# The copies of X's diagonal blocks go from VectorE to ScalarE, with a new order within the step

## The chip, the cores and the metric

The kernel runs on the eight cores of one Trainium2 chip. Each core computes one of the eight rows of the batch (256 tokens of 256 features). The metric is the device time of the slowest core, in microseconds. A core has TensorE (PE, matrix products), VectorE (DVE), ScalarE (ACT), GpSimd (POOL) and SyncE (SP, here only a DMA queue), each with an instruction stream of its own; they meet through semaphores.

## The reference, cut to what matters

`x` is normalised, goes through a gated delta-rule attention with 32 value heads, and the result is multiplied by the silu of a mixture of eight experts:

```python
def step(state, inp):                       # over 256 tokens, per head
    q_t, k_t, v_t, b_t, d_t = inp
    state = state * d_t[..., None, None]
    Sk = jnp.einsum('bhi,bhij->bhj', k_t, state)
    delta = (v_t - Sk) * b_t[..., None]
    state = state + jnp.einsum('bhi,bhj->bhij', k_t, delta)
    o = jnp.einsum('bhi,bhij->bhj', q_t, state)
    return (state, o)
...
y = o * jax.nn.silu(zz)
y = y * jax.lax.rsqrt(jnp.mean(y * y, axis=-1, keepdims=True) + 1e-06) * norm_w
...
Ye = _gelu(x @ w1[e] + b1[e]) @ w2[e] + b2[e]        # per expert e, top 2 by a router
...
xn = _layernorm(x, axis=-1)
s = _L0_attn_ref(xn, ...)
g = _silu(_L0_ffn_ref(xn, ...))
x = x + s * g
```

## The kernel before

Every core does all 16 key heads (each with two value heads) of its batch row, and all eight experts for its own 256 tokens; the router is also run for the other cores' tokens, one batch row ("pair") at a time, since an expert counts as active by the whole batch.

The recurrence over tokens is solved in blocks of 128 tokens. Per head the two value heads and the two blocks give four 128x128 triangular matrices A (the tile `M_A` holds A and the masked scores M). Each I + A is inverted in seven levels: TensorE forms the products of a level, VectorE masks them (`mask`, tile `neg_P`, L1070), ScalarE copies the growing inverse back to SBUF as fp16 (`grow`, tile `BT_XT`). After level 5 the two 64x64 blocks on the diagonal of X lie in `BT_XT`; `unfold` copies them into `XT_final` (L1079, L1080), and after level 6 ScalarE's `grow` 6 casts the off-diagonal block beside them (L736). TensorE's `solve` for the head reads `XT_final` at the very start of the next step.

Every weight is used as a sum of a high and a low fp16 part. The high part comes by a casting DMA from the GpSimd queue (`cast_head`, `cast_expert`: w_hi, expert_hi), the low part is a subtraction on GpSimd (`head_lo` in three pieces, `expert_lo` in four). The same splitting is done for hidden activations (`hidden` on ScalarE makes `hidden_hi`, `hidden_lo` on VectorE the rest, L972) and for the attention matrices (`A_lo`, `M_lo`, `cross_lo`, `qk_lo` on GpSimd).

`drive` runs 18 steps. In step s every engine works on head s (lag 0: projection, convolution, squares, similarities), head s-1 (lag 1: matrices, inverse) and head s-2 (lag 2: solve, outputs, projection back), and on half an expert: an even step also holds the product of an expert with its second weight, an odd one the router of a pair (xoT_hi, xoT_lo, router, logits). The order within a step is written out by hand in a function `step` for each engine, and each engine runs its list in that order, waiting on semaphores. Names used below: `y_mean` (L1108) is VectorE's mean of squares of head s-2, GpSimd's `y_rms` (L557) follows it, and `add` (L1121) uses that; `E_strict` (L518) and `k_norm` (L513) are GpSimd's work for head s; `beta_scaled` (L1022) and `end_decay` (L1051) are small VectorE products. SP only issues loads; its order is not changed.

Of the kernel before, what the change touches and what calls it, by code (L numbers as in the profile page):

```python
# [14 lines left out]
P = 128  # L15
# [7 lines left out]
NLEV = 7  # L23
HALF = P // 2
# [24 lines left out]
def build(nc, A, NB, NHK):  # L49
# [10 lines left out]
    with ExitStack() as c:  # L60
# [397 lines left out]
        def _(pool):  # L458
# [117 lines left out]
            def step(s, at_lag):  # L576
                cast_head(s + 2)
                cast_expert(s + 1)
                head_lo(s + 1, 0)
                head_lo(s + 1, 1)  # L580
                expert_lo(s, 0)
                expert_lo(s, 1)
                expert_lo(s, 2)
                expert_lo(s, 3)
                pair_rstd(s)
                at_lag(1, M_lo)
                at_lag(1, w_out)
# [3 lines left out]
                head_lo(s + 1, 2)
                at_lag(2, rms)
                at_lag(0, qk_lo)
                at_lag(0, E_strict)
# [4 lines left out]
        def _(act):  # L599
# [120 lines left out]
            def grow(x, k):  # L720
                if k < NLEV - 2:
                    for w in range(2):
                        ready(act, s_Z[w], x.j * NLEV + k)
                        if k == 1 and w == 0:
                            spare(act, s_XF, x.j)
                        a.copy(XX[(k + 1) % 2][:, 2 * w:2 * w + 2], b_X[:, 2 * w:2 * w + 2, 0:P + HALF]).then_inc(s_X, 1)  # L726
                else:
# [9 lines left out]
                    ins.then_inc(s_X, 2)  # L737

# [39 lines left out]
            def step(s, at_lag):  # L778
                route(s)
                if s == 0:  # L780
                    decays_b()
                at_lag(2, D_hi, 0)
                at_lag(1, A_hi)
                at_lag(0, silu_z)
                at_lag(2, D_lo, 0)
                at_lag(0, newest, 0)
# [3 lines left out]
                at_lag(1, M_hi)  # L790
# [13 lines left out]
                at_lag(0, qk_hi)  # L804
                hidden(s, 1)
                at_lag(1, grow, 4)
                hidden(s, 2)
                at_lag(1, right_side, 0)
                at_lag(1, grow, 5)
                hidden(s, 3)  # L810
                pair_hi(s)
                hidden(s, 4)
                at_lag(0, v_tok)
# [9 lines left out]
        def _(dve):  # L823
# [339 lines left out]
            def step(s, at_lag):  # L1163
                if s == 0:
# [3 lines left out]
                route_part(s, 0)  # L1168
                at_lag(1, matrix_MA)
                route_part(s, 1)  # L1170
                at_lag(2, residual, 0)
                at_lag(1, end_decay)
                at_lag(1, mask, 0)
                at_lag(1, matrix_cross)
                pair_stats(s)
                at_lag(1, mask, 1)
                at_lag(0, conv, 0, 2)
                at_lag(2, right_side_1)
                at_lag(0, conv, 0, 1)
                at_lag(1, mask, 2)  # L1180
                at_lag(0, conv, 0, 0)
                at_lag(0, conv, 1, 2)
                at_lag(1, mask, 3)
# [38 lines left out]
        def _(pe):  # L1222
# [332 lines left out]
            def step(s, at_lag):  # L1555
                at_lag(2, solve, 0)
                at_lag(0, project_z)
                at_lag(2, residual, 0)
                product(s, 0)
                at_lag(1, level_start)  # L1560
                at_lag(2, correct, 0)
                at_lag(0, project_qk)
                at_lag(1, level, 0)
                at_lag(2, cross)
                product(s, 1)
                at_lag(1, level, 1)
                at_lag(0, project_v)
                product(s, 2)
                if s == 0:
                    beta_cols()  # L1570
                at_lag(1, level, 2)
                at_lag(2, solve, 1)
                product(s, 3)
                bias_only(s)
                at_lag(2, residual, 1)
                at_lag(1, level, 3)
                hidden(s, 0)
                counts(s)
                tail_rows(s)
# [3 lines left out]
                at_lag(1, level, 4)  # L1583
# [95 lines left out]
```

## Time and profile before

| | |
|---|---|
| median of 3 runs | 589.36 us (587.62 to 595.1) |
| the profiled execution: its own time | 593.47 us |
| its span on the slowest core (core 3) | 591.7 us |
| busy, share of the span: TensorE | 427.0 us, 72% |
| VectorE | 463.8 us, 78% |
| ScalarE | 342.4 us, 58% |
| GpSimd | 299.9 us, 51% |
| mean granted TensorE clock, core 3 | 0.865 |

The spans of the eight cores lie between 577.1 and 591.7 us. In the profile an instruction counts as busy from its dispatch to its end, so an instruction that was dispatched and then held up shows as a long one; it is found where the mean of a group is far from its shortest.

### The profile page before, as it was taken

The page shows a single profiled execution, that of the slowest core. Times are in us where ns is not written, and L with a number is a line of the kernel's source. Part 1 is how long each engine was busy: PE and PEld are TensorE (multiplying, and loading weights), DVE is VectorE, ACT ScalarE, POOL GpSimd, SP SyncE. Part 2 cuts the span into 40 slices and gives each one's busy share as a digit, 9 for nine tenths or more (in the row PEclk, how much of TensorE's full clock was granted, in tenths as well). Part 3 has the DMA queues.
Part 4 walks back from the last instruction along what each step waited for, and adds up shares of the span by engine and source line. Part 5 has one row for each costly group of instructions (what it writes and reads, how often), then busy time and mean ns, then how long its engine had stood idle before and what let it go on. Part 6 is the DMA issues. An engine that isn't in the chain of part 4 may idle for free. (4 is left out here: it accounts for less than half of the span.)

```text
span 591.7 us, 11887 instructions; the slowest of 8 cores (577.1 to 591.7 us)
## 1 busy us (share of the span) xinstructions
PE 427.0 (72%) x4122; PEld 350.1 (59%) x4122; DVE 463.8 (78%) x891; ACT 342.4 (58%) x712; POOL 299.9 (51%) x300
## 2 busy tenths in 40 slices
PE   2474669494994859586794949868594959958865
PEld 1353548383883738465683738647493848847744
DVE  2758968989688987889588986889679895879643
ACT  2854738384583917566383936748274855849522
POOL 3674734747164753837156572637347480625300
PEclk9957859898797979979697988979698897989986
DMA  8998460918145371706126170524307130000000
GB/s 177 215 265 198 154 89 29 203 29 201 32 144 83 126 122 28 194 22 204 40 57 173 34 217 11 181 52 164 79 28 205 53 101 10 19 1 2 2 2 18
DMA packets 19467, 58.61 MB, mean 99 GB/s; under 512 B 2312, under 2 KB 6864, under 8 KB 17360
## 3 DMA queue, kind: packets, MB, share of 16 engines
q1 hardware_dynamic: 14800, 43.16, 23.4%
q0 software_dynamic: 4608, 14.68, 15.8%
q8 instruction: 34, 0.56, 0.4%
q14 instruction: 25, 0.20, 0.1%
HBM read 72.21 MB, written 0.31 MB: 123 GB/s over the span
## 5 line engine op out<-in xcount | busy, mean ns | idle before, releaser
L1070 DVE TENSOR_TENSOR neg_P<-inv_B,level_masks 128x512 f16<-128x512 f32 (+1 forms) x112 | 72.4, 647 | 24.3 <-PE inv_BT_XT L1436 10.7
L1079 DVE COPY XT_final<-BT_XT 64x256 f16<-64x256 f16 x16 | 90.2, 5637 | 0.0
L538 POOL TENSOR_TENSOR M_lo<-M_A,M_hi 128x512 f16<-128x512 f32 x16 | 18.5, 1158 | 126.4 <-ACT M_hi L713 126.4
L726 ACT CAST BT_XT<-inv_BT_XT 128x384 f16<-128x384 f32 x160 | 68.9, 486 | 9.7 <-PE inv_BT_XT L1438 8.4
L496 POOL TENSOR_TENSOR expert_lo<-expert_raw,expert_hi 128x512 f16<-128x512 f32 x64 | 71.7, 1148 | 0.9 <-DMA expert_hi<-in_wffn 0.9
L485 POOL TENSOR_TENSOR w_lo<-w_raw,w_hi 128x512 f16<-128x512 f32 x48 | 54.8, 1159 | 10.1 <-DMA w_raw<-in_wattn 5.0
L972 DVE TENSOR_TENSOR hidden_lo<-hidden,hidden_hi 128x256 f16<-128x256 f32 x64 | 48.6, 761 | 2.4 <-ACT hidden_hi L652 2.4
L1000 DVE SCALAR_TENSOR_TENSOR conv<-v_ps,conv_w,conv 128x255 f32<-128x255 f32 (+2 forms) x96 | 41.5, 473 | 1.9 <-ACT conv L670 1.9
L753 ACT CAST D_hi<-solve_ps 128x256 f16<-128x256 f32 x32 | 12.2, 382 | 52.9 <-PE solve_ps L1457 52.9
L1457 PE MATMUL solve_ps<-R_hi,XT_final 128*128 128x128 f16 x64 | 10.2, 250 | 44.9 <-DVE XT_final L1080 43.0
L557 POOL TENSOR_TENSOR y_rms<-y_mean_sq_eps,minus_half 128x4 f32<-128x4 f32 x16 | 16.1, 1008 | 51.8 <-DVE y_mean_sq_eps L1108 51.8
L1000 DVE SCALAR_TENSOR_TENSOR conv<-qk_ps,conv_w,conv 128x255 f32<-128x255 f32 (+2 forms) x96 | 41.4, 473 | 0.1
L1236 PE MATMUL expert_ps<-xoT_hi,rw1h 128*128 128x256 f16 x14 | 4.3, 408 | 48.7 <-DVE xoT_lo L856 48.7
L611 ACT ACTIVATE router_hidden<-expert_ps 128x256 f32<-128x256 f32 x8 | 3.1, 385 | 61.8 <-PE expert_ps L1236 61.8
L1516 PE MATMUL z_out_ps<-w_out_scaled,yT 128*128 128x256 f32 x128 | 35.8, 404 | 4.0 <-DVE attn_sum L1121 3.3
L1429 PE MATMUL inv_B<-neg_P,BT_XT 128*128 128x128 f16 (+1 forms) x320 | 30.4, 215 | 11.0 <-DVE neg_P L1070 11.0
L1314 PE MATMUL expert_ps<-expert_hi,hidden_hi 128*128 128x256 f16 x128 | 36.0, 282 | 0.0
L1314 PE MATMUL expert_ps<-expert_lo,hidden_hi 128*128 128x256 f16 x128 | 35.9, 280 | 0.0
L1314 PE MATMUL expert_ps<-expert_hi,hidden_lo 128*128 128x256 f16 x128 | 35.6, 278 | 0.0
L649 ACT ACTIVATE hidden<-expert_ps,b 128x256 f32<-128x256 f32 x64 | 30.6, 477 | 8.4 <-PE expert_ps L1298 6.4
L1298 PE MATMUL expert_ps<-xT_hi,expert_hi 128*128 128x256 f16 x128 | 25.4, 281 | 13.4 <-POOL expert_lo L496 8.0
L1457 PEld LDWEIGHTS solve_ps<-R_hi,XT_final 128*128 128x128 f16 x64 | 6.3, 121 | 47.2 <-issue 45.9
(289 smaller groups left out, 1532.9 us busy)
## 6 DMA issues: line engine op xcount, KB each, us to landing
expert_raw<-in_wffn SPq DMA_DIRECT2D x16, 1024.0 KB, 8.0
w_raw<-in_wattn SPq DMA_DIRECT2D x16, 768.0 KB, 5.2
expert_hi<-in_wffn POOLq DMA_DIRECT2D x16, 512.0 KB, 9.3
w_hi<-in_wattn POOLq DMA_DIRECT2D x16, 384.0 KB, 7.3
decay_rows<-decay_scratch SPq DMA_DIRECT2D x16, 256.0 KB, 9.2
w_out_raw<-in_wattn SPq DMA_DIRECT2D x16, 256.0 KB, 3.9
gin_rows<-gin_scratch SPq DMA_DIRECT2D x16, 128.0 KB, 2.9
x_other<-in_x SPq DMA_DIRECT2D x7, 256.0 KB, 8.1
```

What stands on the lines that cost most here:

```text
L485: g.tensor_tensor(wl[:, h % HRING, cols], wraw[:, h % HRAW, cols], wh[:, h % HRING, cols], ALU.subtract).then_inc(s_wlo, 1)
L496: g.tensor_tensor(el[:, u % ERING, cols], eraw[:, u % ERAW, cols], eh[:, u % ERING, cols], ALU.subtract).then_inc(s_elo, 1)
L649: a.activation(g32[:, n % 2], hid_ps, ACT.Gelu, bias=b1[:, n:n + 1]).then_inc(s_g32, 1)
L726: a.copy(XX[(k + 1) % 2][:, 2 * w:2 * w + 2], b_X[:, 2 * w:2 * w + 2, 0:P + HALF]).then_inc(s_X, 1)
L972: v.tensor_tensor(gl[:, n % IC], g32[:, n % 2], gh[:, n % IC], ALU.subtract).then_inc(s_gl, 1)
L1000: ins = v.scalar_tensor_tensor(cv[:, m, old:], raw_ps[half][:, m % 2 * T:(m % 2 + 1) * T - old], cw[:, n:n + 1], cv[:, m, old:], ALU.mult, ...
L1070: v.tensor_tensor(nP[:, :, 0:wd], b_B[:, :, 0:wd], nmask[:, k:k + 1, 0:wd].to_broadcast([P, 4, wd]), ALU.mult).then_inc(s_nP, 1)
L1079: v.tensor_copy(XF[x.p][0:HALF, :, 0:HALF], done[0:HALF, :, P:])
L1298: last = mm(hid_ps, w[:, slot, kk * I + k * P:kk * I + (k + 1) * P], x[:, kk, :], start=(m == 0 and kk == 0), stop=(m == 2 and kk == KH - 1))
L1314: last = mm(eout[:, t, :], x[:, k, t * P:(t + 1) * P], w[:, slot, k * H:(k + 1) * H], start=(k == 0 and m == 0 and t == 0), stop=(k == IC ...
L1429: last = mm(b_B[:, u, 0:wd], left, nP[:, u, 0:wd], start=False, stop=(k == NLEV - 2), skip_group_check=True)
L1516: last = mm(rows(b_z)[:, ch, :], yT[x.p][:, w, ch * P:(ch + 1) * P], wos[:, x.p, w * H:(w + 1) * H], start=True, stop=True)
```

## The change

Four things are edited. `unfold` leaves VectorE and is written, with the same waits and the same two copies, for ScalarE. The wait of `grow` on `s_XF` (the copies of the head before must have read `BT_XT`) goes, since reader and writer are now on one engine. `unfold` stands in ScalarE's list behind `right_side` 0. And the hand-written order in `step` is set anew on all four engines; nothing else is added or removed. The core of the diff:

```diff
@@ -721,8 +721,6 @@
                     for w in range(2):
                         ready(act, s_Z[w], x.j * NLEV + k)
-                        if k == 1 and w == 0:
-                            spare(act, s_XF, x.j)
                         a.copy(XX[(k + 1) % 2][:, 2 * w:2 * w + 2], b_X[:, 2 * w:2 * w + 2, 0:P + HALF]).then_inc(s_X, 1)
@@ -736,6 +734,15 @@
+            def unfold(x):
+                act.wait_ge(s_X, 2 * (x.j * NLEV + NLEV - 1))
+                spare(act, s_dd[1], x.j, 2)
+                if x.j == 0:
+                    act.wait_ge(s_cst, 8)
+                done = XX[(NLEV - 1) % 2]
+                a.copy(XF[x.p][0:HALF, :, 0:HALF], done[0:HALF, :, P:])
+                a.copy(XF[x.p][HALF:P, :, HALF:], done[HALF:P, :, P:]).then_inc(s_XF, 1)
@@ -1070,15 +1078,6 @@
-            def unfold(x):
-                dve.wait_ge(s_X, 2 * (x.j * NLEV + NLEV - 1))
-                spare(dve, s_dd[1], x.j, 2)
-                if x.j == 0:
-                    dve.wait_ge(s_cst, 8)
-                done = XX[(NLEV - 1) % 2]
-                v.tensor_copy(XF[x.p][0:HALF, :, 0:HALF], done[0:HALF, :, P:])
-                v.tensor_copy(XF[x.p][HALF:P, :, HALF:], done[HALF:P, :, P:]).then_inc(s_XF, 1)
...
@@ -576,22 +576,22 @@
                 cast_head(s + 2)
                 cast_expert(s + 1)
+                at_lag(1, w_out)
+                expert_lo(s, 0)
+                expert_lo(s, 1)
...
@@ -1555,42 +1553,42 @@
                 hidden(s, 5)
+                at_lag(1, level, 5)
                 pair_transposes(s)
```

VectorE, from `y_mean` in step 2 (an even one) to the first products of step 3; before:

```order
L1108 SCALAR_TENSOR_TENSOR y_mean_sq_eps<-z_out_ps,q_eps 128x4
L1070 TENSOR_TENSOR neg_P<-inv_B,level_masks 128x512
L1012 RECIPROCAL k_inverse_square_sum<-qk_square_sums 128x2
L1014 TENSOR_SCALAR q_eps<-qk_square_sums 128x2
L972 TENSOR_TENSOR hidden_lo<-hidden,hidden_hi 128x256
L1121 SCALAR_TENSOR_TENSOR attn_sum<-z_out_ps,y_rms,attn_sum 128x256 x2
L972 TENSOR_TENSOR hidden_lo<-hidden,hidden_hi 128x256
L1070 TENSOR_TENSOR neg_P<-inv_B,level_masks 128x4x64
L1079 COPY XT_final<-BT_XT 64x4x64
L1080 COPY XT_final<-BT_XT 64x4x64
L1022 TENSOR_TENSOR beta_scaled<-gin_beta_cols,k_inverse_square_sum 128x4
L1121 SCALAR_TENSOR_TENSOR attn_sum<-z_out_ps,y_rms,attn_sum 128x256 x2
```

The same place in the changed kernel, whose lines are numbered anew:

```order
L1107 SCALAR_TENSOR_TENSOR y_mean_sq_eps<-z_out_ps,q_eps 128x4
L980 TENSOR_TENSOR hidden_lo<-hidden,hidden_hi 128x256
L1078 TENSOR_TENSOR neg_P<-inv_B,level_masks 128x512
L1030 TENSOR_TENSOR beta_scaled<-gin_beta_cols,k_inverse_square_sum 128x4
L1120 SCALAR_TENSOR_TENSOR attn_sum<-z_out_ps,y_rms,attn_sum 128x256 x2
L980 TENSOR_TENSOR hidden_lo<-hidden,hidden_hi 128x256
L1078 TENSOR_TENSOR neg_P<-inv_B,level_masks 128x4x64
L980 TENSOR_TENSOR hidden_lo<-hidden,hidden_hi 128x256
L1120 SCALAR_TENSOR_TENSOR attn_sum<-z_out_ps,y_rms,attn_sum 128x256 x2
L1051 SCALAR_TENSOR_TENSOR M_A<-qk_ps,beta_scaled,E_incl_strict 128x256 x4
```

The two copies are gone, the last `hidden_lo` stands ahead of the second `add`, and `beta_scaled` stands ahead of the first.

GpSimd, from `y_rms` of one step to the middle of the next; before:

```order
L557 TENSOR_TENSOR y_rms<-y_mean_sq_eps,minus_half 128x4
L525 TENSOR_TENSOR qkT<-conv_silu,qkT 128x2x2x128
L518 TENSOR_TENSOR E_incl_strict<-E_incl_strict,small_inputs 128x512
L465 DMA w_hi<-in_wattn 128x1536
L476 DMA expert_hi<-in_wffn 128x2048
L485 TENSOR_TENSOR w_lo<-w_raw,w_hi 128x512 x2
L496 TENSOR_TENSOR expert_lo<-expert_raw,expert_hi 128x512 x4
L538 TENSOR_TENSOR M_lo<-M_A,M_hi 128x512
L552 TENSOR_SCALAR w_out_scaled<-w_out_raw,norm_w 128x512
L532 TENSOR_TENSOR A_lo<-M_A,A_hi 128x512
L544 TENSOR_TENSOR cross_lo<-M_A_cross,cross_hi 128x512
```

The same stretch in the changed kernel:

```order
L557 TENSOR_TENSOR y_rms<-y_mean_sq_eps,minus_half 128x4
L518 TENSOR_TENSOR E_incl_strict<-E_incl_strict,small_inputs 128x512
L513 TENSOR_TENSOR k_norm<-qk_square_sums,plus_half 128x2
L465 DMA w_hi<-in_wattn 128x1536
L476 DMA expert_hi<-in_wffn 128x2048
L552 TENSOR_SCALAR w_out_scaled<-w_out_raw,norm_w 128x512
L496 TENSOR_TENSOR expert_lo<-expert_raw,expert_hi 128x512 x2
L538 TENSOR_TENSOR M_lo<-M_A,M_hi 128x512
L496 TENSOR_TENSOR expert_lo<-expert_raw,expert_hi 128x512 x2
L485 TENSOR_TENSOR w_lo<-w_raw,w_hi 128x512 x3
L532 TENSOR_TENSOR A_lo<-M_A,A_hi 128x512
L544 TENSOR_TENSOR cross_lo<-M_A_cross,cross_hi 128x512
```

Behind the two DMA issues stand three instructions in place of six before the one that waits for ScalarE's M_hi; `w_lo` and half of `expert_lo` have moved behind `M_lo`, `qkT` (qk_lo) ahead of `y_rms`, and `k_norm` to the end of the step.

## Rows read from the trace of the kernel before

**Rows 1.** Groups by line: line, engine, operation, count | busy us, mean ns | idle before

```profile
L1079 DVE COPY XT_final<-BT_XT 64x256 f16<-64x256 f16 x16 | 90.2, 5637 | 0.0
```

**Rows 2.** Instructions of tile XT_final: count, ns min/median/max, first and last start

```profile
L1079 DVE COPY XT_final<-BT_XT x16: 204/7374/7384, 79.0 to 567.5; 64x256 f16<-64x256 f16 x16
...
L736 ACT CAST XT_final<-inv_BT_XT x16: 366/366/367, 82.2 to 568.9; 64x256 f16<-64x256 f32 x16
```

**Rows 3.** Timeline, VectorE, end of an even step: start us, us, instruction [idle before <-releaser]

```profile
308.94 0.16 DVE L1108 SCALAR_TENSOR_TENSOR y_mean_sq_eps<-z_out_ps,q_eps 128x4 f32<-128x4 f32 x1 [0.52 <-PE z_out_ps L1506]
...
311.34 1.49 DVE L972 TENSOR_TENSOR hidden_lo<-hidden,hidden_hi 128x256 f16<-128x256 f32 x1
...
313.09 7.38 DVE L1079 COPY XT_final<-BT_XT 64x256 f16<-64x256 f16 x1
...
321.93 1.65 DVE L1043 SCALAR_TENSOR_TENSOR M_A<-qk_ps,beta_scaled,E_incl_strict 128x256 f32<-128x256 f32 x4
```

**Rows 4.** Timeline, GpSimd, the same even step

```profile
297.39 1.16 POOL L538 TENSOR_TENSOR M_lo<-M_A,M_hi 128x512 f16<-128x512 f32 x1 [14.08 <-ACT M_hi L713]
298.54 1.57 POOL L552 TENSOR_SCALAR w_out_scaled<-w_out_raw,norm_w 128x512 f32<-128x512 f32 x1
...
305.16 0.73 POOL L513 TENSOR_TENSOR k_norm<-qk_square_sums,plus_half 128x2 f32<-128x2 f32 x1 [2.81 <-DVE qk_square_sums L1007]
...
309.18 1.01 POOL L557 TENSOR_TENSOR y_rms<-y_mean_sq_eps,minus_half 128x4 f32<-128x4 f32 x1 [2.16 <-DVE y_mean_sq_eps L1108]
...
311.29 1.26 POOL L518 TENSOR_TENSOR E_incl_strict<-E_incl_strict,small_inputs 128x512 f32<-128x512 f32 x1
312.50 0.65 POOL L465 DMA_DIRECT2D w_hi<-in_wattn  x1
...
313.69 2.27 POOL L485 TENSOR_TENSOR w_lo<-w_raw,w_hi 128x512 f16<-128x512 f32 x2
315.91 4.47 POOL L496 TENSOR_TENSOR expert_lo<-expert_raw,expert_hi 128x512 f16<-128x512 f32 x4
```

**Rows 5.** Timeline, TensorE and then ScalarE, the same even step

```profile
310.34 0.28 PE L1429 MATMUL inv_B<-neg_P,BT_XT 128*128 128x64 f16 x4
...
310.57 0.38 PE L1298 MATMUL expert_ps<-xT_hi,expert_hi 128*128 128x256 f16 x2
...
311.57 1.10 PE L1516 MATMUL z_out_ps<-w_out_scaled,yT 128*128 128x256 f32 x4 [0.17 <-DVE attn_sum L1121]
...
311.43 0.48 ACT L649 ACTIVATE hidden<-expert_ps,b 128x256 f32<-128x256 f32 x1
312.00 0.41 ACT L652 CAST hidden_hi<-hidden 128x256 f16<-128x256 f32 x1
...
313.73 0.37 ACT L736 CAST XT_final<-inv_BT_XT 64x256 f16<-64x256 f32 x1 [0.84 <-PE inv_BT_XT L1442]
```

**Rows 6.** Timeline, the odd step ahead of it: ScalarE's xoT_hi, then VectorE

```profile
275.59 0.59 ACT L606 CAST xoT_hi<-expert_ps 128x512 f16<-128x512 f32 x1 [0.25 <-PE expert_ps L1230]
...
283.66 0.69 DVE L856 TENSOR_TENSOR xoT_lo<-expert_ps,xoT_hi 128x512 f16<-128x512 f32 x1
...
287.98 1.66 DVE L1043 SCALAR_TENSOR_TENSOR M_A<-qk_ps,beta_scaled,E_incl_strict 128x256 f32<-128x256 f32 x4
```

**Rows 7.** Timeline, a late step with no DMA issue: GpSimd, then VectorE

```profile
517.04 4.66 POOL L496 TENSOR_TENSOR expert_lo<-expert_raw,expert_hi 128x512 f16<-128x512 f32 x4
...
517.62 0.84 DVE L1079 COPY XT_final<-BT_XT 64x256 f16<-64x256 f16 x1
```

**Rows 8.** Timeline, ends of the first two steps: GpSimd's k_norm, then VectorE

```profile
34.92 1.58 POOL L513 TENSOR_TENSOR k_norm<-qk_square_sums,plus_half 128x2 f32<-128x2 f32 x1 [3.29 <-DVE qk_square_sums L1007]
...
40.35 7.61 DVE L1022 TENSOR_TENSOR beta_scaled<-gin_beta_cols,k_inverse_square_sum 128x4 f32<-128x4 f32 x1
...
70.59 8.17 DVE L972 TENSOR_TENSOR hidden_lo<-hidden,hidden_hi 128x256 f16<-128x256 f32 x2
```

**Rows 9.** A stretch at a step's start: us, busy by engine, granted clock, DMA share

```profile
253.40:256.10 2.70, 2.52 (x13) 1.75 (x13) 1.94 (x6) 0.81 (x3) 0.00 (x0) 0.50 0.00 0
```

More of the change, by code:

```diff
@@ L578, in step @@
                 cast_expert(s + 1)
+                at_lag(1, w_out)
+                expert_lo(s, 0)
+                expert_lo(s, 1)
+                pair_rstd(s)
+                at_lag(1, M_lo)
+                expert_lo(s, 2)
+                expert_lo(s, 3)
                 head_lo(s + 1, 0)
                 head_lo(s + 1, 1)
[L581 to L587, printed above, removed]
+                head_lo(s + 1, 2)
                 at_lag(1, A_lo)
                 at_lag(1, cross_lo)
+                at_lag(0, qk_lo)
+                at_lag(2, rms)
+                at_lag(0, E_strict)
                 at_lag(0, k_norm)
[L591 to L594, printed above, removed]
             drive(step)
@@ L779, in step @@
                 route(s)
+                at_lag(2, D_hi, 0)
                 if s == 0:
                     decays_b()
-                at_lag(2, D_hi, 0)
                 at_lag(1, A_hi)
                 at_lag(0, silu_z)
+                at_lag(1, M_hi)
+                at_lag(0, newest, 0)
                 at_lag(2, D_lo, 0)
-                at_lag(0, newest, 0)
                 at_lag(1, grow, 0)
@@ L789, in step @@
                 gelu_b1(s, 0)
-                at_lag(1, M_hi)
                 at_lag(1, grow, 1)
@@ L807, in step @@
                 hidden(s, 2)
+                hidden(s, 3)
+                at_lag(1, grow, 5)
+                pair_hi(s)
                 at_lag(1, right_side, 0)
-                at_lag(1, grow, 5)
-                hidden(s, 3)
-                pair_hi(s)
+                at_lag(1, unfold)
                 hidden(s, 4)
-                at_lag(0, v_tok)
                 hidden(s, 5)
@@ L1163, in step @@
             def step(s, at_lag):
+                route_part(s, 0)
+                at_lag(1, matrix_MA)
+                pair_stats(s)
+                route_part(s, 1)
+                at_lag(1, end_decay)
+                at_lag(2, residual, 0)
+                at_lag(1, mask, 0)
                 if s == 0:
@@ L1178, in step @@
                 at_lag(2, right_side_1)
+                at_lag(1, mask, 2)
                 at_lag(0, conv, 0, 1)
-                at_lag(1, mask, 2)
                 at_lag(0, conv, 0, 0)
+                at_lag(1, mask, 3)
                 at_lag(0, conv, 1, 2)
-                at_lag(1, mask, 3)
                 bias_sum(s)
@@ L1574, in step @@
                 bias_only(s)
+                at_lag(1, level, 3)
                 at_lag(2, residual, 1)
-                at_lag(1, level, 3)
+                counts(s)
+                if s == 0:
+                    beta_cols()
+                tail_rows(s)
                 hidden(s, 0)
-                counts(s)
-                tail_rows(s)
                 at_lag(2, correct, 1)
@@ L1589, in step @@
                 at_lag(2, out, 0)
-                at_lag(1, level, 5)
                 hidden(s, 3)
```

47 lines of the change are left out of this document (19 added, 28 removed).

## The prediction

> **What bounds the kernel now.** I read the groups of instructions by line first. VectorE's first copy of a diagonal block, 64x256 f16, stands there 16 times with 90.2 us, 5.6 us each [rows 1]. The tile's own list shows that this is no work: the shortest took 0.20 us, the median 7.37 us; ScalarE's cast of the same size into the same tile took 0.37 us every time [rows 2]. The timeline of one step tells what the copy waits for. Call T the start of y_mean (L1108), here 308.94. The copy starts at T+4.15, lasts 7.38 and ends at 320.47 [rows 3]; GpSimd's run of work that began with the weight DMAs at 312.50 ends with the last expert_lo at 320.38 [rows 4]. So a VectorE instruction that comes while GpSimd issues these DMAs gets its operands only when GpSimd runs dry. It isn't the copy as such: at the end of the first two steps a 128x4 product (7.61 us) and a hidden_lo (two of them 8.17 us) were caught in the same place [rows 8]. Nor does every run of GpSimd work do it: where no DMA stood right ahead, four expert_lo ran 4.66 us and the copy, coming in their midst, took 0.84 us [rows 7].
>
> What the wait holds up: M_A of the next head, the first link of the inverse's chain, starts at 321.93, T+13.0 [rows 3]. ScalarE casts the last quarter of X at 313.73 and then has nothing [rows 5]; TensorE stands until `solve`, and at its start the granted clock is 0.50, the lower level of 1.2 GHz [rows 9]. In the steps with a router pair (odd s) xoT_lo, the router and its logits come behind the copy too, and M_A 4.32 behind xoT_lo [rows 6]. Twelve copies wait like this, so with the two early catches 14 step ends of 18 are bound by it.
>
> **The change part by part.** *The copies.* VectorE loses 32 instructions; ScalarE gets 32. Their price there is bounded by the cast of the same size, 0.37 us [rows 2], and below by 0.20, what VectorE's free copy took; I take 0.37. They stand behind hidden 3 and right_side, ahead of the last cast, in a stretch where ScalarE has nothing from 314.1 on [rows 5], and cost nothing; without that cover 0.74 a step. ScalarE's cast never varied by more than 1 ns, GpSimd busy or not [rows 2], so I expect no wait there.
>
> *GpSimd's order.* From y_mean on it now runs y_rms, E_strict, k_norm, the two DMA issues, w_out, two expert_lo, and then waits for M_hi of the next step. By rows 4: y_rms starts at T+0.24 and takes 1.01, E_strict 1.26, k_norm 0.73; so the DMAs start at T+3.24, end 1.19 later (312.50 to 313.69), and w_out (1.57) and two of the four expert_lo (2.24) end the run at T+8.2. The run behind a DMA is now 3.8 us long where it was 6.7 (313.69 to 320.38) [rows 4]. M_lo, the other expert_lo, three w_lo and A_lo, cross_lo, qk_lo follow M_hi some 12 us in one piece with no DMA ahead; they must be done by the next y_mean. M_lo started 9.4 us behind M_A (297.39 [rows 4] and 287.98 [rows 6]); M_hi is cast earlier now, and 12 us more leave nothing late for a y_mean 21 us behind M_A (308.94 less 287.98).
>
> *VectorE's order.* Behind y_mean come hidden_lo 1, mask 5, beta_scaled, add 0, hidden_lo 2, mask 6, hidden_lo 3, add 1, M_A. All that were seen caught read from SBUF alone [rows 1, 8]; here these are the hidden_lo and beta_scaled. hidden_lo 2 came at 311.34 [rows 3], T+2.4, when E_strict now ends: it passes. hidden_lo 3 waits for ScalarE: TensorE may start hidden 3 where the level's products stood, at 310.34 instead of 310.57; to the gelu it takes 0.86, from gelu to the end of the cast 0.98 [rows 5]; so hidden_lo 3 comes at T+3.28. That is a dead heat with the DMAs at T+3.24. One row tips it: k_norm, 0.73 when alone [rows 4], took 1.58 at the end of step 0, where VectorE's scan, which reads from SBUF alone, ran across it [rows 8]. hidden_lo 2 runs across k_norm's start by 0.3 to 0.4, and so puts the DMAs off by some 0.1 to 0.2, to T+3.4. I take hidden_lo 3 as just ahead.
>
> *The sum when nothing is caught.* Even s: add 1 follows TensorE's out 1 (311.57, 1.10 long [rows 5]) at T+3.75, M_A at T+4.6 in place of T+13.0: 8.4 saved. Behind it the stats and end_decay can still meet the rest of GpSimd's run (M_A takes 1.65 and ends at T+6.3, the run at T+8.2): 0 to 1.9 lost, I take 1.0. That leaves 7.4. Odd s: xoT_hi is cast at 275.59, 0.59 long [rows 6], now a little earlier as hidden 3 is; xoT_lo starts at 276.05 in place of 283.66, and M_A still 4.32 behind it: 7.6 saved. Six pairs of steps: 6 x 15.0 = 90. At the ends of steps 0 and 1 y_rms isn't there yet and I let the catch stay, 5.0 long (1.19 + 3.8) in place of 7.6 and 7.8: 5. The step at 517 loses short waits: 3. Together 98 of the 593.5 us of the profiled execution (span 591.7, 1.8 around it): 495.5. That execution lies 4.1 above the median of 589.36, so I forecast **491 us**.
>
> *What I put at nothing.* TensorE's clock: z_out's products fill 2.5 us at 0.50 [rows 9], and at the upper level (2.4 GHz) would fill half of it. If TensorE no longer stops for long, up to 1.2 us a step come back; but ScalarE now casts M_hi ahead of the newest tap, so the chain gains less: 0 to 14 us, taken as 0. Of the rest of the order (levels and products on TensorE, convolutions on VectorE) the same instructions stand between M_A and y_mean; x_other moves ahead of yT by two instructions, in odd steps alone.
>
> *A rule.* By the rows a caught instruction waits through several GpSimd instructions [rows 3, 4]. The Trainium skill (SBUF — State Buffer, section on the two separate sides) says that VectorE, in a two-port mode or with two SBUF inputs, and GpSimd share a port pair that is locked for a whole instruction, and that ScalarE has its own. The trace agrees on who waits; on how long it agrees only at 517 us. By that rule a catch would cost one instruction; its price is a rival below.
>
> **The rivals.**
> - *hidden_lo 3 comes just behind the DMA issue.* It then stands from T+3.3 to T+8.2, as the product and the hidden_lo [rows 8] did. In even steps it (0.35) and add 1 (0.8) then put M_A at T+9.35 in place of T+13.0; in odd steps it comes 4.9 late, of which xoT_lo had 0.5 to spare: 276.05 becomes 280.45 against 283.66. Saved are 3.65 and 3.2: 6 x 6.85 + 8 = 49, so 544.5, and 540 by the median. Were hidden_lo 2 caught already, mask 6 too would come late: 0.7 a step more, 548. For it speaks a margin of about 0.1 us, against it k_norm's delay.
> - *The catch lasts one instruction, or falls in some steps only.* One GpSimd instruction is at most 1.57 [rows 4]: 12 x 1.57 = 19 over my sum, 510; half the steps caught gives 515. This is also what the Trainium skill's rule would give.
> - *Slower.* GpSimd's long piece behind M_lo holds VectorE instructions through all of it as the run behind the DMA does. It is 12 us a step; what decides is a wait above 8.2 us a step, 98/12. x_other or the scan would have to fall into its first quarter: a wait of 9.5 gives 491 + 12 x 9.5 = 605. Against it: the copy at 517 was let in after one instruction [rows 7], and x_other stands 13 us behind M_A.
> - *The change does not do what it says*: ScalarE's copies wait like VectorE's did. Then the time stays near 589. ScalarE's constant 0.37 [rows 2] speaks against it.
>
> **How the numbers follow.** Nothing caught 0.45, hidden_lo caught 0.33, between the two 0.14, no gain 0.04, slower 0.04. The likeliest is 491 by itself, from 471 (no loss behind M_A: 6; the clock: 14) to 500. The catch is too near to be left out, so the range goes from 470 to 548 and leaves out less than 2 in 10. About 2% is what a measurement can tell from no change here: faster by more 0.92, within 0.04, slower 0.04.
>
> **What would show it.** The copies stand on ScalarE with about 0.37 us. hidden_lo's longest is near 0.4 to 1.5 us if I am right, 4 to 5 us if the first rival is; in that case its start lies behind w_hi's DMA issue. M_A starts some 5 us behind y_mean in even steps, or 9. TensorE's clock at a step's start stands above 0.50. What would make me wrong: another VectorE instruction that reads from SBUF alone and comes in the 1.2 us of the DMA issues, or `solve` waiting for ScalarE's copies.

## The result, and the profile after

| | before | after |
|---|---|---|
| median | 589.74 us (587.62 to 595.1, 4 runs) | 478.25 us (476.36 to 506.38, 4 runs) |
| profiled execution | 593.47 us, span 591.7 | 479.31 us, span 477.4 |
| TensorE / VectorE busy | 427.0 / 463.8 us | 401.6 / 361.6 us |
| ScalarE / GpSimd busy | 342.4 / 299.9 us | 349.4 / 303.8 us |
| mean granted clock, core 3 | 0.865 | 0.918 |

The ratio is 0.809, 95% interval 0.799 to 0.819; two executions after (506.38 and 477.19 us), in which one die's cores had a lower granted clock than the other's, are left out of it. Forecast were 491 us and 470 to 548.

T is again the start of y_mean in a step. The copies now, by the list of the tile XT_final, and hidden_lo by its own list (count, ns min/median/max):

```profile
L743 ACT COPY XT_final<-BT_XT x16: 390/392/393, 79.8 to 448.6; 64x256 f16<-64x256 f16 x16
L744 ACT COPY XT_final<-BT_XT x16: 401/402/402, 80.2 to 449.0; 64x256 f16<-64x256 f16 x16
...
L980 DVE TENSOR_TENSOR hidden_lo<-hidden,hidden_hi x64: 407/426/3276, 36.2 to 427.5; 128x256 f16<-128x256 f32 x64
```

ScalarE's copies never wait: shortest and longest lie within 3 ns, where VectorE's took 0.20 to 7.38 us [rows 2]. Of 64 hidden_lo one is held for long, at the end of step 1. VectorE's timeline at the end of an even step (T=106.23), and from T=128.97 of the odd one behind it, to be set beside rows 3 and 6:

```profile
106.23 0.16 DVE L1107 SCALAR_TENSOR_TENSOR y_mean_sq_eps<-z_out_ps,q_eps 128x4 f32<-128x4 f32 x1
...
109.58 0.41 DVE L980 TENSOR_TENSOR hidden_lo<-hidden,hidden_hi 128x256 f16<-128x256 f32 x1
...
110.84 1.65 DVE L1051 SCALAR_TENSOR_TENSOR M_A<-qk_ps,beta_scaled,E_incl_strict 128x256 f32<-128x256 f32 x4
...
113.35 1.55 DVE L1059 TENSOR_TENSOR end_decay_scaled<-E_incl_strict,beta_scaled 128x2 f32<-128x2 f32 x1
...
128.97 0.16 DVE L1107 SCALAR_TENSOR_TENSOR y_mean_sq_eps<-z_out_ps,q_eps 128x4 f32<-128x4 f32 x1
...
133.14 0.69 DVE L864 TENSOR_TENSOR xoT_lo<-expert_ps,xoT_hi 128x512 f16<-128x512 f32 x1 [0.41 <-ACT xoT_hi L606]
...
136.15 1.66 DVE L1051 SCALAR_TENSOR_TENSOR M_A<-qk_ps,beta_scaled,E_incl_strict 128x256 f32<-128x256 f32 x4
```

And GpSimd's in that even step, beside rows 4:

```profile
109.01 0.88 POOL L513 TENSOR_TENSOR k_norm<-qk_square_sums,plus_half 128x2 f32<-128x2 f32 x1
109.85 0.64 POOL L465 DMA_DIRECT2D w_hi<-in_wattn  x1
...
111.05 1.59 POOL L552 TENSOR_SCALAR w_out_scaled<-w_out_raw,norm_w 128x512 f32<-128x512 f32 x1
112.60 2.27 POOL L496 TENSOR_TENSOR expert_lo<-expert_raw,expert_hi 128x512 f16<-128x512 f32 x2
```

In the kernel before, y_mean of the odd step of rows 6 starts here:

```profile
271.88 0.16 DVE L1108 SCALAR_TENSOR_TENSOR y_mean_sq_eps<-z_out_ps,q_eps 128x4 f32<-128x4 f32 x1
```

M_A follows y_mean by 4.61 us (before 12.99 [rows 3]) and in the odd step by 7.18 (before 287.98 less 271.88, 16.10). hidden_lo 3 comes at T+3.35, 0.27 ahead of the DMA issues at T+3.62. end_decay meets the rest of GpSimd's run and takes 1.55 us; its shortest in this kernel is 0.15.

### The profile page after: what moved, and what is told of

It reads as the page before. It is cut to its first block, busy times and chain, and to the rows that moved or that the text cites. A ratio compares the mean times of both kernels' runs of the same rounds, so it can differ in the third digit from the quotient of the medians.

```text
span 477.4 us, 11873 instructions; the slowest of 8 cores (459.9 to 477.4 us)
## 1 busy us (share of the span) xinstructions
PE 401.6 (84%) x4122; PEld 334.2 (70%) x4122; DVE 361.6 (76%) x859; ACT 349.4 (73%) x744; POOL 303.8 (64%) x300
## 4 chain that ended last, share of the span: by engine, by line
PE 40%; DVE 27%; ACT 11%; issue 11%; DMA 7%; POOL 2%; SPq 1%; DVEq 0%; ACTq 0%; POOLq 0%
DVE conv L1008 9%; PE z_out_ps L1514 7%; DVE neg_P L1078 6%; PE expert_ps L1296 5%; PE expert_ps L1312 5%; DMA x_other<-in_x 4%; ACT L649 4%; PE z_out_ps L1504 3%; ACT hidden L649 2%; DVE attn_sum L1120 2%; PE z_out_ps L1339 2%; DVE end_decay_scaled L1059 2%; DVE M_A L1051 2%; PE qk_ps L1339 2%; ACT y_squares L770 2%
## 5 line engine op out<-in xcount | busy, mean ns | idle before, releaser
L557 POOL TENSOR_TENSOR y_rms<-y_mean_sq_eps,minus_half 128x4 f32<-128x4 f32 x16 | 20.1, 1257 | 88.7 <-DVE y_mean_sq_eps L1107 88.7
L1514 PE MATMUL z_out_ps<-w_out_scaled,yT 128*128 128x256 f32 x128 | 36.9, 414 | 3.8 <-DVE attn_sum L1120 2.2
L980 DVE TENSOR_TENSOR hidden_lo<-hidden,hidden_hi 128x256 f16<-128x256 f32 x64 | 33.9, 530 | 6.4 <-ACT hidden_hi L652 5.3
L1312 PE MATMUL expert_ps<-expert_hi,hidden_hi 128*128 128x256 f16 x128 | 35.0, 274 | 0.0
L1120 DVE SCALAR_TENSOR_TENSOR attn_sum<-z_out_ps,y_rms,attn_sum 128x256 f32<-128x256 f32 x62 | 27.1, 478 | 9.8 <-PE z_out_ps L1514 9.4
L1436 PE MATMUL inv_BT_XT<-BT_XT,neg_P 128*128 128x192 f16 x256 | 31.9, 248 | 0.0
L1427 PEld LDWEIGHTS inv_B<-neg_P,BT_XT 128*128 128x128 f16 x320 | 21.7, 99 | 13.5 <-DVE neg_P L1078 12.1
L652 ACT CAST hidden_hi<-hidden 128x256 f16<-128x256 f32 x64 | 25.9, 405 | 5.1
L1514 PEld LDWEIGHTS z_out_ps<-w_out_scaled,yT 128*128 128x128 f32 x128 | 23.3, 202 | 7.9 <-issue 5.7
L1051 DVE SCALAR_TENSOR_TENSOR M_A<-qk_ps,beta_scaled,E_incl_strict 128x256 f32<-128x256 f32 x64 | 26.5, 476 | 1.1
```

Source lines behind the costliest of these rows:

```text
L1051: ins = v.scalar_tensor_tensor(AM[:, w, ch], sims[:, ch], bp[:, ch, w:w + 1], EE[:, :, 2 * w + ch, :], ALU.mult, ALU.mult)
L1120: ins = v.scalar_tensor_tensor(acca[:, ch, :], rows(b_z)[:, ch, :], yr[x.p][:, ch, w:w + 1], (accf if last else acca)[:, ch, :], ALU.mult, ...
L1312: last = mm(eout[:, t, :], x[:, k, t * P:(t + 1) * P], w[:, slot, k * H:(k + 1) * H], start=(k == 0 and m == 0 and t == 0), stop=(k == IC ...
L1427: last = mm(b_B[:, u, 0:wd], left, nP[:, u, 0:wd], start=False, stop=(k == NLEV - 2), skip_group_check=True)
L1514: last = mm(rows(b_z)[:, ch, :], yT[x.p][:, w, ch * P:(ch + 1) * P], wos[:, x.p, w * H:(w + 1) * H], start=True, stop=True)
```

## The experiments

Twelve kernels; "ratio" is against the kernel before, run on the same chip. Not all of the twelve ran on one chip, and the median of the kernel before was 589.7 to 594.0 us in these sessions, so a difference of a few us between two of them says little.

### The copies alone: e1_copies_alone

```diff
 ScalarE, step:    at_lag(1, grow, 5)
+                  at_lag(1, unfold)
 VectorE, step:    at_lag(1, mask, 6)
-                  at_lag(1, unfold)
```

> The kernel before, with the two copies of the diagonal blocks on ScalarE (behind the fifth grow, and without grow's wait on the copies) and every other instruction in its old place. My theory (a VectorE instruction that reads from SBUF alone and comes while GpSimd issues the weight DMAs stands until GpSimd's run is over): the place of the copies at T+4.15 falls to beta_scaled, which reads from SBUF alone too. In even steps it comes in the DMA issues and stands some 7 us; in odd steps it comes behind xoT_lo, just after the issues, and either stands too or waits for one w_lo. 550 to 592 us, beta_scaled's longest above 6 us. Rival (the copies as such are what waits; with them the wait is gone): 12 times 7.4 us less, 490 to 505 us, beta_scaled near 0.15 us throughout. Rival (the gain is the new order's alone): 585 to 592 us with nothing long on VectorE.

575.35 us, ratio 0.967 (0.959 to 0.975). The copies took 0.40 us each on ScalarE, and on VectorE beta_scaled stood in their place. First beta_scaled in an odd and in an even step, then GpSimd in that odd step:

```profile
269.80 5.62 DVE L1030 TENSOR_TENSOR beta_scaled<-gin_beta_cols,k_inverse_square_sum 128x4 f32<-128x4 f32 x1
...
301.93 7.32 DVE L1030 TENSOR_TENSOR beta_scaled<-gin_beta_cols,k_inverse_square_sum 128x4 f32<-128x4 f32 x1
```

```profile
268.70 2.29 POOL L485 TENSOR_TENSOR w_lo<-w_raw,w_hi 128x512 f16<-128x512 f32 x2
270.93 4.47 POOL L496 TENSOR_TENSOR expert_lo<-expert_raw,expert_hi 128x512 f16<-128x512 f32 x4
```

The move named in the change is worth 3% by itself: the hold passes to the next instruction that can be held. In the odd step beta_scaled came 1.1 us after the issues were over, amid w_lo, and stood to the run's end at 275.40 (270.93 and 4.47) all the same. So the run behind a DMA issue also holds an instruction that comes late into it.

### The order alone: e2_order_alone

```diff
 the changed kernel, VectorE, step:
                   at_lag(1, mask, 6)
+                  at_lag(1, unfold)
                   hidden_lo(s, 3)
```

> The changed kernel's order on all engines, with the two copies on VectorE, between mask 6 and hidden_lo 3 (and grow's wait on them back). My theory: the first copy comes at about T+3.35, ahead of the DMA issues at T+3.6, and passes; the second copy or hidden_lo 3, some 0.2 to 0.4 later, comes in them and stands to the end of GpSimd's run at about T+7.5. Each of the 12 steps with a full run loses 3.3 to 3.8 us: 510 to 528 us. Rival (the copies matter only by their own 0.4 us of work): 478 to 485 us. Rival (a copy on VectorE waits 7.4 us wherever it stands): above 550 us.

486.89 us, ratio 0.820 (0.813 to 0.827): nearest to the first rival's 478 to 485, but outside all three ranges. Both copies passed in some 0.22 us each, and hidden_lo 3, half a microsecond into the DMA issues, took 0.85 in the even step and 0.42 in the odd one (VectorE in both, then GpSimd in the even one):

```profile
160.80 0.85 DVE L972 TENSOR_TENSOR hidden_lo<-hidden,hidden_hi 128x256 f16<-128x256 f32 x1
...
184.12 0.42 DVE L972 TENSOR_TENSOR hidden_lo<-hidden,hidden_hi 128x256 f16<-128x256 f32 x1
```

```profile
160.32 0.64 POOL L465 DMA_DIRECT2D w_hi<-in_wattn  x1
...
161.52 1.59 POOL L552 TENSOR_SCALAR w_out_scaled<-w_out_raw,norm_w 128x512 f32<-128x512 f32 x1
```

So the order does nearly all, and with it the copies' place is worth little: 8.6 us by the times (486.89 less 478.25), 0.011 by the ratios, whose intervals overlap. And arriving in the DMA issues isn't enough to be held to the end of GpSimd's run, on which the prediction was built. The two lengths of hidden_lo become plain with f1 and f2.

### The margin: e4_k_norm_first

```diff
+                at_lag(0, k_norm)
                 at_lag(2, rms)
                 at_lag(0, E_strict)
-                at_lag(0, k_norm)
```

> The changed kernel with k_norm put ahead of y_rms on GpSimd, where it is done while GpSimd waits for y_mean. So the DMA issues start about 0.85 us earlier, at T+2.75 in place of T+3.6, and end at T+3.95. hidden_lo 3, which comes at T+3.35, falls into them. My theory (the margin of the changed kernel was 0.27 us): hidden_lo 3 stands to the end of GpSimd's run, about 4 us, and the 12 steps lose 3.5 to 4 us each: 515 to 528 us, hidden_lo's longest near 4 to 4.5 us. Rival (a caught instruction waits for one GpSimd instruction): 478 to 498 us, hidden_lo's longest below 1.7 us.

476.05 us, ratio 0.802 (0.796 to 0.808). hidden_lo 3 came in the midst of the issues and passed (VectorE, then GpSimd; the last row is from the odd step behind):

```profile
157.45 0.43 DVE L980 TENSOR_TENSOR hidden_lo<-hidden,hidden_hi 128x256 f16<-128x256 f32 x1
```

```profile
156.84 0.64 POOL L465 DMA_DIRECT2D w_hi<-in_wattn  x1
...
158.07 1.57 POOL L552 TENSOR_SCALAR w_out_scaled<-w_out_raw,norm_w 128x512 f32<-128x512 f32 x1
...
180.96 1.57 POOL L552 TENSOR_SCALAR w_out_scaled<-w_out_raw,norm_w 128x512 f32<-128x512 f32 x1 [0.69 <-PE z_out_ps L1514]
```

My theory of the dead heat fell. What stands behind the issues here is w_out, which waits for TensorE's second `out`; in the kernel before it was w_lo, free to run [rows 4]. That gave a new theory and the next two runs.

### What stands behind the issues: f1_w_out_behind, f2_waits_left

```diff
 f1:             cast_expert(s + 1)
-                at_lag(1, w_out)
                 expert_lo(s, 0)
                 expert_lo(s, 1)
+                at_lag(1, w_out)
 f2, on top:     cast_expert(s + 1)
+                at_lag(1, w_out_waits)      # w_out's three wait_ge, no work
                 expert_lo(s, 0)
```

> The kernel of the run e4_k_norm_first (k_norm ahead of y_rms), in which w_out is also put behind the two expert_lo. There hidden_lo 3 came 0.6 us into the DMA issues and passed in 0.43 us. What stood behind the issues was w_out, which waits for TensorE's second out and so could not start before T+3.9; in the kernel before it was w_lo, which waits for nothing. Now an expert_lo that waits for nothing stands there. New theory (a free GpSimd instruction behind the issues holds VectorE from the issue on; one that still waits for a semaphore does not): hidden_lo 3 stands from T+3.35 to the end of the run at T+7.8, 4 to 4.5 us, and the time is 510 to 525 us. Rival (a fp32 tensor_tensor of two SBUF inputs is let through while DMAs are issued, whatever follows): 474 to 480 us, hidden_lo at 0.4 us.

> The kernel of the run f1_w_out_behind, in which only w_out's waits on semaphores (for TensorE's second out, among them) are left at the old place, ahead of the two expert_lo. The instruction behind the DMA issues is the same expert_lo as there, but it can't start before TensorE has ended out, at about T+3.9. New theory (what counts is that the instruction behind the issues still waits): hidden_lo 3 passes as with w_out, 0.4 to 0.9 us, and the time is 474 to 480 us. Rival (what counts is the kind of instruction, tensor_tensor or tensor_scalar): hidden_lo stands 4 us or more, 510 to 525 us.

f1: 513.52 us, ratio 0.867 (0.860 to 0.874). VectorE and GpSimd at the end of an even step (T=160.62), and the first DMA issue there with its KB and the us from issue to landing:

```profile
163.95 3.15 DVE L980 TENSOR_TENSOR hidden_lo<-hidden,hidden_hi 128x256 f16<-128x256 f32 x1
```

```profile
163.34 0.65 POOL L465 DMA_DIRECT2D w_hi<-in_wattn  x1
...
164.53 2.28 POOL L496 TENSOR_TENSOR expert_lo<-expert_raw,expert_hi 128x512 f16<-128x512 f32 x2
166.78 1.76 POOL L552 TENSOR_SCALAR w_out_scaled<-w_out_raw,norm_w 128x512 f32<-128x512 f32 x1
```

```profile
w_hi<-in_wattn POOLq DMA_DIRECT2D x1, 384.0 KB, 6.3
```

f2: 475.25 us, ratio 0.804 (0.799 to 0.808). VectorE at the end of step 1 and of a later even step, TensorE's second `out` in the latter, and GpSimd there and in the odd step behind:

```profile
77.72 2.79 DVE L986 TENSOR_TENSOR hidden_lo<-hidden,hidden_hi 128x256 f16<-128x256 f32 x1 [0.19 <-ACT hidden_hi L658]
...
156.90 0.42 DVE L986 TENSOR_TENSOR hidden_lo<-hidden,hidden_hi 128x256 f16<-128x256 f32 x1
```

```profile
156.22 1.10 PE L1520 MATMUL z_out_ps<-w_out_scaled,yT 128*128 128x256 f32 x4
```

```profile
156.30 0.65 POOL L465 DMA_DIRECT2D w_hi<-in_wattn  x1
...
157.55 2.27 POOL L496 TENSOR_TENSOR expert_lo<-expert_raw,expert_hi 128x512 f16<-128x512 f32 x2
...
180.42 2.27 POOL L496 TENSOR_TENSOR expert_lo<-expert_raw,expert_hi 128x512 f16<-128x512 f32 x2 [0.71 <-PE z_out_ps L1520]
```

The same hidden_lo, 0.6 us into the issues, ahead of the same expert_lo: held where that is free, let through where it still waits (in f2 `out` ended at 157.32, after hidden_lo had come at 156.90). 38 us (513.52 less 475.25) hang on three waits. Two controls lie within the runs. At the end of f2's step 1 there is no `out` to wait for yet, and hidden_lo, 0.97 us into the issues, stood 2.79 us ahead of the same expert_lo. And in e2 `out` had ended at 160.48 in the even step, before hidden_lo came, but ended only at 184.40 in the odd one: there it took 0.42, here 0.85, until w_out began. So a wait that is already met does not let VectorE through. One number of f1 was off: the held instruction ended at 167.10, just behind the start of w_out (166.78), and not at the run's end (168.54), so 3.15 us and not 4 to 4.5. It also shows that the weight transfer isn't what holds, for that landed only at 169.6 (163.34 and 6.3).

### Does w_out let VectorE in: g3_w_out_amid

```diff
 the kernel before, GpSimd, step:
                 head_lo(s + 1, 1)
+                at_lag(1, w_out)
                 expert_lo(s, 0)
...
                 at_lag(1, M_lo)
-                at_lag(1, w_out)
```

> The kernel before, with w_out put between the two w_lo and the four expert_lo on GpSimd; copies on VectorE, nothing else moved. The copy comes in the DMA issues as before. In the run f1_w_out_behind the held instruction was let in ahead of w_out, not at the end of the run. If w_out lets VectorE in: the first copy takes 2.7 to 3.0 us in place of 7.4, but another instruction that reads from SBUF alone is held behind it through the expert_lo, and the time is 560 to 590 us. If only the end of the run does: the copy takes 8.9 to 9.0 us, and the time is 595 to 615 us.

587.31 us, ratio 0.988 (0.983 to 0.993; two executions). VectorE in an even step, and GpSimd:

```profile
307.85 2.97 DVE L1079 COPY XT_final<-BT_XT 64x256 f16<-64x256 f16 x1
...
311.50 5.23 DVE L1022 TENSOR_TENSOR beta_scaled<-gin_beta_cols,k_inverse_square_sum 128x4 f32<-128x4 f32 x1
```

```profile
310.69 1.57 POOL L552 TENSOR_SCALAR w_out_scaled<-w_out_raw,norm_w 128x512 f32<-128x512 f32 x1
312.24 4.47 POOL L496 TENSOR_TENSOR expert_lo<-expert_raw,expert_hi 128x512 f16<-128x512 f32 x4
```

The copy is let in as w_out begins (it ends at 310.82); beta_scaled, coming while w_out runs, is held to the end of the four expert_lo behind it (316.71). Why w_out lets VectorE in, its kind or its (by then met) waits, stays open.

### The DMA issues at the end of the run: e3_dma_late, e3b_copies_dma_late

```diff
 the kernel before, GpSimd, step:
-                cast_head(s + 2)
-                cast_expert(s + 1)
                 head_lo(s + 1, 0)
...
                 expert_lo(s, 3)
+                cast_head(s + 2)
+                cast_expert(s + 1)
```

> The kernel before, copies on VectorE, in which the two weight DMAs are issued behind the four expert_lo (where GpSimd's run ends) instead of ahead of the two w_lo. Nothing else moves. My theory: it is the DMA issue ahead of the run that lets the run hold VectorE; without it the copies wait for one GpSimd instruction at most, 0.2 to 1.3 us, and the 12 steps lose about 6.5 us each less: 500 to 520 us. Rival (any unbroken run of GpSimd work holds such a copy to its end): 585 to 592 us, copies at 6 to 7 us. Rival (it is the copy's own form that is slow): the same, near 589 us.

> The kernel before with two edits and no other change of order: the copies on ScalarE as in e1_copies_alone, and the DMA issues behind the four expert_lo as in e3_dma_late. If what the change gains is the end of the long waits, and the rest of its new order is worth little: 12 steps lose the copies' 1.9 us of the run e3_dma_late, of which beta_scaled takes up to 0.8 us again: 484 to 497 us, within 4% of the changed kernel's 478. If the new order of levels, casts and products is worth something of its own: 500 to 510 us.

e3: 509.74 us, ratio 0.858 (0.851 to 0.865). Its copies, by the tile's list (count, ns min/median/max):

```profile
L1079 DVE COPY XT_final<-BT_XT x16: 207/835/953, 72.2 to 481.4; 64x256 f16<-64x256 f16 x16
L1080 DVE COPY XT_final<-BT_XT x16: 224/1101/1106, 73.0 to 481.6; 64x256 f16<-64x256 f16 x16
```

The same six low-part instructions, still in one piece, let VectorE in after each one, once no DMA issue stands right ahead of them: each of the two copies waits for one instruction and not for six. e3b, the copies on ScalarE as well: 483.61 us, ratio 0.817 (0.812 to 0.822). So two edits to the old order come within 5.4 us of the changed kernel; the rest of the new order adds no more than that on balance, with what it loses in step 1 (f3, below) counted in.

### GpSimd's list as before: g4_old_gpsimd

```diff
 the changed kernel, GpSimd, step:
-                at_lag(1, w_out)
+                head_lo(s + 1, 0)
+                head_lo(s + 1, 1)
                 expert_lo(s, 0)
...              (the rest of the list as before too)
```

> The changed kernel with GpSimd's list as in the kernel before (two w_lo and four expert_lo behind the DMA issues, w_out and M_lo behind them); the copies stay on ScalarE and the other three engines keep the new order. My theory (the shorter run and w_out's place behind the issues are part of the gain): hidden_lo 3 is let in at the end of E_strict, but the statistics and end_decay, which come at T+6.5 to T+9, stand to the end of the run at about T+11.8: 5 us in even steps and 2 to 3 us in odd ones: 505 to 535 us. Rival (moving the copies is enough once the other engines have the new order): 478 to 485 us.

526.96 us, ratio 0.887 (0.885 to 0.889). VectorE at the start of a step, and the end of GpSimd's run, which lasts from 283.73 to 290.4:

```profile
285.15 0.74 DVE L849 BATCH_NORM_STATS2 ln_stats<-x_other 128x6 f32<-128x256 f32 x2
...
286.08 4.38 DVE L1059 TENSOR_TENSOR end_decay_scaled<-E_incl_strict,beta_scaled 128x2 f32<-128x2 f32 x1
```

```profile
285.97 4.48 POOL L496 TENSOR_TENSOR expert_lo<-expert_raw,expert_hi 128x512 f16<-128x512 f32 x4
```

As expected, but for the statistics: they read one fp32 tensor from SBUF and pass in the midst of the run; end_decay reads two and is held. With the rest of the change in place GpSimd's new list is worth 49 us (526.96 less 478.25) of the 111.

### The cover on ScalarE: g2_copies_twice

```diff
                 a.copy(XF[x.p][0:HALF, :, 0:HALF], done[0:HALF, :, P:])
+                a.copy(SC[x.p][0:HALF], done[0:HALF, :, P:])
+                a.copy(SC[x.p][HALF:P], done[HALF:P, :, P:])
                 a.copy(XF[x.p][HALF:P, :, HALF:], done[HALF:P, :, P:]).then_inc(s_XF, 1)
```

> The changed kernel with ScalarE's two copies made twice, the extra pair into a spare tile that nobody reads, ahead of the copy that releases the block. It adds 0.8 us to ScalarE in each of 16 steps. In the changed kernel ScalarE's last cast of a step comes 0.15 us behind the copies. My theory (the copies are nearly covered): of the added 0.8 us some 0.3 to 0.6 us reach the next step's start, 5 to 10 us in all: 483 to 488 us. Rival, by the prediction (cover for more): below 480 us. Rival (ScalarE has become the bound): 16 times 0.8 us and more, 491 us or above.

476.68 us, ratio 0.802 (0.800 to 0.805), against 478.25 for the changed kernel: nothing that can be measured. The prediction's "at nothing" held with 0.8 us to spare, and my later doubt fell: from M_A to M_A over a pair of steps it takes as long as in the changed kernel but for 0.1 us.

### A wait that the new order brought: f3_first_stats_late, g1_first_stats_later

```diff
 f3 (on e4):
-                pair_stats(s)
+                if s != 1:
+                    pair_stats(s)
...
                 at_lag(1, matrix_cross)
+                if s == 1:
+                    pair_stats(s)
 g1: the same two lines behind at_lag(0, conv, 0, 0)
```

> The kernel of the run e4_k_norm_first, in which the statistics of the first pair alone (in step 1) go back behind M_A_cross, where they stood in the kernel before. In the changed kernel VectorE waits there 9.79 us for the load of x_other, with the first masks queued behind. My theory (the new order lost 6 to 7.5 us there, which hides a part of the gain): the time falls from 476 to 468 to 471 us. Rival (the load only moves the wait, for the same work is late at the end of step 1 anyway): 475 to 477 us.

> The kernel of the run f3_first_stats_late, in which the first pair's statistics stand still later in step 1, behind the convolution of the keys. There VectorE still waited 5.45 us for x_other's load, which landed at 52.3. My theory (masks and convolutions that wait for nothing now fill that time): 4 to 5 us less than that kernel, 461 to 463 us, and no wait of VectorE for x_other above 1 us. Rival (GpSimd's M_lo, which stands behind this pair's root, becomes late and holds the low parts of step 2): no gain, 465 to 467 us.

In the changed kernel VectorE stands 9.79 us in step 1, waiting for a load:

```profile
54.45 0.75 DVE L849 BATCH_NORM_STATS2 ln_stats<-x_other 128x6 f32<-128x256 f32 x2 [9.79 <-DMA x_other<-in_x]
```

f3: 465.98 us, ratio 0.787 (0.783 to 0.791), 10 us below e4 and more than I expected, although the statistics still wait 5.45 us there. It is the fastest along with g1: 465.56 us, ratio 0.783 (0.780 to 0.786), which gained nothing more. There the wait for x_other is gone, but M_lo and two expert_lo, which stand behind the pair's root on GpSimd, come late, and VectorE waits 4.21 us for an expert product instead: the rival's mechanism.

## Why the prediction was right, and where not

**The direction, the place and most of the size were right.** Even steps: M_A at T+4.6, measured 4.61. xoT_lo at T+4.17 (276.05 less 271.88), measured 133.14 less 128.97, 4.17. hidden_lo 3 at T+3.28 (the terms given for it add up to 3.24), measured 3.35. ScalarE's copies 0.37, measured 0.39 and 0.40, at no cost (g2).

**The reason for one step was wrong.** "A VectorE instruction that comes while GpSimd issues these DMAs gets its operands only when GpSimd runs dry" holds only where the instruction behind the issues is free to run. Nor does the hold always last until GpSimd runs dry: in f1 it ended as w_out began. hidden_lo 3 did come ahead of the issues, as forecast, but that was luck of no consequence: e4 and f2 put it into them, and it passed. The first rival, to which 0.33 went, could not have happened with w_out right behind the issues: where w_out's waits were already met (e2, even steps), hidden_lo took 0.85 us and not 4.9. Where an expert_lo stands there (f1), it costs 37.5 us (513.52 less 476.05). What the prediction read as an accident of timing was settled by the order on GpSimd.

**The sum** came out at 98 and the profiled executions differ by 114.2 us. By the starts of M_A in both traces:

| term | forecast | measured |
|---|---|---|
| even end of a step, y_mean to M_A | 8.4 | 12.99 - 4.61 = 8.4 |
| odd end | 7.6 | 16.10 - 7.18 = 8.9 |
| M_A to the next y_mean, odd step | -1.0 | 18.19 - 18.13 = 0.1 |
| the same, even step | 0 | 20.96 - 19.03 = 1.9 |
| a pair, and six pairs | 15.0, 90 | 19.3, in all 113.3 (the first 17.4) |
| up to step 2's M_A | 5 | 83.81 - 85.68 = -1.9 |
| the two steps behind the pairs | 3 | 9.0 |
| from the last M_A to the end | 0 | 42.5 - 48.6 = -6.2 |

*The clock was taken at 0 and is the largest miss.* The stretches from M_A to y_mean, of an even and an odd step, in four kernels (start and end, us, busy of PE, PEld, DVE, ACT, POOL, granted clock, DMA share, GB/s). Before:

```profile
287.98:308.94 20.96, 20.60 (x216) 18.13 (x215) 15.16 (x33) 15.56 (x32) 6.82 (x6) 0.92 0.08 20
321.93:340.13 18.20, 16.82 (x200) 14.43 (x200) 15.54 (x40) 15.13 (x31) 7.71 (x8) 0.90 0.13 28
```

e3, an even one and an odd one, and e3b, an odd one, both in the old order:

```profile
243.08:262.09 19.01, 18.66 (x214) 16.92 (x213) 15.07 (x33) 15.34 (x32) 9.46 (x10) 1.00 0.41 81
270.54:289.41 18.87, 17.50 (x200) 14.89 (x198) 15.52 (x39) 15.11 (x31) 11.06 (x12) 0.86 0.39 85
```

```profile
106.13:123.31 17.18, 14.90 (x199) 13.03 (x197) 15.65 (x40) 15.01 (x31) 13.29 (x14) 1.00 0.60 81
```

After:

```profile
136.15:155.18 19.03, 18.66 (x214) 16.98 (x213) 15.20 (x36) 15.59 (x33) 11.51 (x11) 1.00 0.49 150
159.78:177.90 18.12, 16.05 (x208) 13.70 (x206) 17.75 (x41) 16.27 (x35) 14.93 (x15) 1.00 0.62 144
```

With the long stand of TensorE gone, the clock stays at its upper level (2.4 GHz) through the step. e3 shows what the clock is worth within one kernel: its odd stretches take 18.87 us at 0.86, and every other one of them 17.18 at 1.00, as e3b's does. In the old order the even stretch goes from 20.96 at 0.92 to 19.01 at 1.00 and the odd one from 18.20 at 0.90 to 17.18 at 1.00: 1.95 and 1.02 a pair, some 18 us over six pairs, above the 14 that I allowed. In the odd stretch the gain doesn't show, since end_decay's wait (1.55 less 0.15 is 1.4; I had put 1.0 for stats and end_decay together) takes it back; in e4, where end_decay took 0.71, the stretch is 17.67 (176.37 less 158.70). The odd ends gained 1.3 more from the clock too: from xoT_lo to M_A it took 3.01 us at 1.00 in place of 4.32 [rows 6] at 0.50, and it takes 3.01 at 1.00 in e3 as well, in the old order.

*The two losses were not seen.* "x_other moves ahead of yT" I noticed, but not that the pair's statistics move ahead of the masks: in step 1 they wait 9.79 us for a load, and f3, which puts them back, is 10 us faster than e4. Of the two early catches, put at 5.0 us each, the first did not happen and the second took 3.28 us, so the loss hid a gain larger than forecast: in f3 step 2's M_A starts at 75.80, 8.0 us ahead of 83.81. At the end, from one windows row of each kernel, before first:

```profile
564.88:581.95 17.07, 11.81 (x86) 8.61 (x86) 5.99 (x15) 5.59 (x13) 1.04 (x1) 0.79 0.00 1
```

```profile
445.72:467.68 21.96, 16.90 (x86) 11.96 (x86) 5.64 (x13) 7.00 (x15) 1.04 (x1) 0.52 0.00 1
```

The same 86 matrix products run at a clock of 0.52 in place of 0.79, and the stretch takes 4.9 us longer. The traces say where to look: this stretch takes 18.7 to 18.9 us at 0.63 to 0.64 in e1, e3 and e3b, which keep the old order on TensorE, and 22.0 to 22.3 us at 0.52 in e2, e4, f3 and g4, which have the new one. So neither the copies' place (e2) nor GpSimd's list (g4) makes it. Which part of the order does was not tested.

**The rivals.** "One instruction only" is borne out without a DMA issue right ahead (e3: 0.84 and 1.10 us) and contradicted behind one, where the hold lasts through six instructions (7.38 us [rows 3, 4]). Held were instructions with two SBUF inputs and the fp16 copies (hidden_lo, beta_scaled, end_decay, the copies); statistics with one fp32 input were not (g4), which my "reads from SBUF alone" had lumped together. The rule of the Trainium skill ("SBUF — State Buffer", section on the two separate sides) has the shared port pair locked for a whole instruction, against VectorE in a two-port mode or with two SBUF inputs: on who is held the runs agree with it, as far as they show (in which mode a copy runs, no trace tells), on how long only where no DMA issue stands right ahead. "Slower" did not come: the long piece behind M_lo never held VectorE for more than an instruction (x_other's longest is 1.18 us), and ScalarE's copies never waited.

## What to carry to other kernels

An instruction that is held up by a neighbour's work is not cured by moving it: the next one that can be held takes its place (e1, 3%), and the cure is to change what holds (e3, 14%, by moving two DMA issues on GpSimd behind its run). After an edit to a hand-written order, look in the first and last steps too, where loads haven't landed and a wait put ahead of others holds all that is queued behind it. When a long stall goes, count what the engines' clock gives back in the stretches behind it, from rows at either level.

## What the runs showed of the hardware that was not expected

- GpSimd work behind a DMA issue holds VectorE's two-input SBUF instructions and its fp16 copies from the issue on, if the instruction behind the issue is free; while that still waits for a semaphore, they pass (f1 3.15 us, f2 0.42 us, for the same hidden_lo and expert_lo). A wait that is met by then does not let them pass (e2's even steps 0.85 us, f2's step 1 2.79 us).
- The hold goes through several instructions (5.62 us for one that came amid the first w_lo, e1) and ends as w_out, a scaling, begins, even within the run (f1, g3), while an instruction that comes when w_out runs already is held by what follows (g3, 5.23 us). The same instructions without a DMA issue right ahead let VectorE in one by one (e3).
- It isn't the transfer: in f1 the hold ended 2.5 us before the weights landed. What in GpSimd's queue makes the difference was not found.
